# A second output bank and one bank fewer for exponential tiles in the first attention, with both stage borders rearranged

**Profiler page.** One profiled execution on the slowest core, in us unless ns is written; L12 is line 12 of the kernel. 1 busy time (PEld: TensorE's weight loads), 2 busy tenths in 40 slices (PEclk: granted clock), 3 DMA queues, 4 the chain that ended last, 5 costly groups with the idle time before them and its releaser, 6 DMA issues.

```text
span 1491.7 us, 20278 instructions
## 1 busy us (share of the span) xinstructions
PE 1345.0 (90%) x7712; PEld 884.2 (59%) x7712; DVE 903.8 (61%) x1136; ACT 652.4 (44%) x1179; POOL 587.4 (39%) x576
## 2 busy tenths in 40 slices
PE   5898989898988986699999999998999999999983
PEld 3676767676766764487888888874344444444331
DVE  5487878787878777513232222246777777777640
ACT  3233333333433333324233223325767776767671
POOL 3143434353534344525100103223556756756533
PEclk9899999999999997699999999998999999999986
DMA  6433334343333335031201003305646556545421
GB/s 196 105 99 93 98 89 113 87 111 92 94 107 95 80 96 158 32 124 60 85 1 55 31 0 113 43 12 135 105 82 147 108 93 146 108 94 119 86 59 58
DMA packets 71473, 134.57 MB, mean 90 GB/s; under 512 B 17944, under 2 KB 23456, under 8 KB 71376
## 3 DMA queue, kind: packets, MB, share of 16 engines
q1 hardware_dynamic: 62864, 123.15, 33.5%
q0 software_dynamic: 8224, 9.52, 2.4%
q10 hardware_dynamic: 288, 0.59, 0.2%
HBM read 56.65 MB, written 13.21 MB: 47 GB/s over the span
## 4 chain that ended last, share of the span: by engine, by line
PE 60%; DVE 21%; DMA 6%; POOL 5%; issue 4%; ACT 2%; SPq 2%; ACTq 0%; POOLq 0%; DVEq 0%
PE ps L25 12%; PE ps L26 11%; PE ps L27 11%; DVE a_PT L196 6%; PE ps L1046 6%; PE ps L1057 6%; DVE a_mx L370 5%; PE ps L281 5%; DVE a_rsum L385 3%; PE ps L242 3%; PE ps L261 2%; PE ps L1027 1%; DMA a_QKS<-a_mrow 1%; DMA a_recips<-recips_rows 1%; DMA a_flat<-sums_rows 1%
## 5 line engine op out<-in xcount | busy, mean ns | idle before, releaser
L1139 DVE TENSOR_REDUCE a_mx<-ps 128x2 f32<-128x1024 f32 x248 | 299.6, 1222 | 98.0 <-PE ps L1027 98.0
L1104 ACT ACTIVATE a_PT<-ps 128x512 f32<-128x512 f32 x512 | 273.0, 595 | 109.6 <-PE ps L1046 109.3
L196 POOL TENSOR_TENSOR a_PT<-a_PT 128x256 f32<-128x256 f32 (+1 forms) x128 | 149.1, 1194 | 273.8 <-PE ps L281 273.8
L1046 PE MATMUL ps<-a_QKS 49*128 49x512 f32 x512 | 198.7, 465 | 16.0 <-ACT a_PT L1104 8.4
L689 DVE TENSOR_TENSOR m_g_lo<-m_g,m_g_hi 128x512 fp32r<-128x512 f32 x64 | 47.3, 739 | 257.4 <-ACT m_g_hi L642 257.0
L1027 PE MATMUL ps<-a_QKS 48*128 48x512 f32 x496 | 190.2, 470 | 5.9 <-DMA a_QKS<-a_srcM 2.9
L1046 PEld LDWEIGHTS ps<-a_QKS 49*128 49x128 f32 x512 | 83.2, 191 | 175.7 <-ACT a_PT L1104 118.3
L370 DVE TENSOR_REDUCE a_mx<-ps 128x1 f32<-128x512 f32 x256 | 163.2, 679 | 29.1 <-PE ps L242 28.8
L331 ACT ACTIVATE a_PT<-ps 128x512 f32<-128x512 f32 x256 | 137.6, 593 | 71.2 <-PE ps L261 71.1
L637 ACT ACTIVATE m_g<-ps,m_b_col 128x512 f32<-128x512 f32 x64 | 44.1, 689 | 230.5 <-PE ps L27 230.4
L1057 PE MATMUL ps<-a_PT,a_V 128*32 128x512 f32 x1024 | 139.6, 618 | 0.2 <-ACT a_PT L1104 0.2
(11 more groups left out here) (141 smaller groups left out, 2607.2 us busy)
## 6 DMA issues: line engine op xcount, KB each, us to landing
a_QKS<-a_srcM SPq DMA_DIRECT2D x128, 128.0 KB, 4.9
a_QKS<-a_srcA SPq DMA_DIRECT2D x126, 96.0 KB, 2.1
a_QKS<-a_srcB SPq DMA_DIRECT2D x126, 96.0 KB, 2.2
a_QKS<-a_srcC SPq DMA_DIRECT2D x126, 96.0 KB, 2.2
a_stage<-hT SPq DMA_DIRECT2D x32, 256.0 KB, 2.9
m_stage<-w SPq DMA_DIRECT2D x16, 512.0 KB, 5.2
a_QKS<-a_srcA SPq DMA_DIRECT2D x64, 128.0 KB, 4.6
a_recips<-recips_rows POOLq DMA_DIRECT2D x32, 256.0 KB, 3.8
```

The costliest lines, as they stand in the source:

```text
L196: eng.tensor_tensor(PT[:, head, 0:width], PT[:, head, 0:width], PT[:, head, width:2 * width], ALU.add).then_inc(step_sem, 1)
L1046: pe.matmul(psum[:, bank, :], QKS[rows, slot, pair, L + kt * P:L + (kt + 1) * P], QKS[rows, slot, pair, 0:L], start=True, stop=True).then_ ...
L1104: act.activation(PT[:, kt, 2 * a + pair, :], psum[:, c.piece % ST_BANKS, :], ACT.Exp, scale=SCALE).then_inc(ring_done, 1)
L1139: dve.tensor_reduce(mx[:, v % 2, q, pair:pair + 3:2], psum[:, bank:bank + 2, :], AX_X, ALU.max).then_inc(gen_released, 1)
```

**Old kernel.**

- median of three runs: 1495.94 us
- the profiled execution: 1493.56 us, span 1491.7 us
- PE busy: 1345.0 us (90%)
- DVE busy: 903.8 us (61%)
- ACT busy: 652.4 us (44%)
- POOL busy: 587.4 us (39%)
- mean granted TensorE clock: 0.946 of full speed

**Reference program.**

```python
# stage 1, cross attention of 256 latent rows over 256 + 256 keys, 16 heads of 32
residual = latents                                   # (8, 256, 512)
h = concatenate([x, latents], axis=1)
q = latents @ q_w + q_b
kmat, v = split(h @ kv_w + kv_b)
attn = softmax(where(mask, q @ kmat.T / DH, -inf))   # for each head
attn_out = attn @ v
attn_out = attn_out @ out_w + out_b + residual
# stage 2, MLP
out = rmsnorm(attn_out, postnorm_w)
x = gelu(out @ mlp_w1 + mlp_b1) @ mlp_w2 + mlp_b2 + residual   # hidden width 2048
# stage 3, attention over channels first data: 256 channels, 512 positions, 16 heads of 16
q, k, v = Wq @ x, Wk @ context, Wv @ context         # (8, 256, 512)
out = softmax(q.T @ k * D ** -0.5) @ v               # for each head
y = Wo @ out + bo + x
```

**Patch.** In the first attention the output of a unit goes to one of two banks in turn (2 and 7), and the ring of banks for the exponential tiles shrinks from three to two. The last four units no longer fold their exponentials on VectorE and GpSimd: TensorE sums the four key tiles with 16 matmuls a unit in place of 4. At the first border, the MLP's loads, statistics and first weight splits are spread inside the last four units; its first four transposes use four banks, and its `M1` 0 to 3 stand together between the last products and the last output projection. At the second border, the second projection, the next batch's load, and the row maxima of the first ten score tiles of unit 1 (`SE`) go into the last MLP pass, the last between the halves of its products; the first seven pieces of the ring get banks of their own.

```diff
-    ST_BANKS = 3
+    ST_BANKS = 2
     GEN = (3, 4, 5, 6)
-    OBANK = 7
+    OBANK = (2, 7)
     PT_HEADS = 2 * HPG
+    DIRECT = UNITS - 4
...
-            out += [("ADD", u - 1, 0)] * (j == 1 and u > 0)
+            out += [("ADD", u - 1, 0)] * (j == 1 and 0 < u <= DIRECT)
...
-    END = [("AV", UNITS - 1, 0), ("AV", UNITS - 1, 1), ("ADD", UNITS - 1, 0), ("AV", UNITS - 1, 2),
-           ("N", UNITS - 1, 0), ("OUT", B - 1, 0), ("OUT", B - 1, 1)]
+    END = [("AV", UNITS - 1, 0), ("AV", UNITS - 1, 1), ("AV", UNITS - 1, 2), ("N", UNITS - 1, 0), ("OUT", B - 1, 0), ("OUT", B - 1, 1)]
...
+    def obank(u):
+
+        return OBANK[u % 2]
...
                     pe.wait_ge(exp_done, PIECES * (u + 1))
                     if u == 0:
                         pe.wait_ge(ones_ready, 1)
-                    else:
-                        pe.wait_ge(o_scaled, u)
-                if x == 2:
+                    elif u > 1:
+                        pe.wait_ge(o_scaled, u - 1)
+                if x == 2 and u < DIRECT:
                     pe.wait_ge(added, 2 * (u + 1))
                     pe.wait_ge(added_pool, 2 * (u + 1))
-                for kt in ((0, 1), (2, 3), (0,))[x]:
+                bank = obank(u)
+                for kt in ((0, 1), (2, 3), (0,) if u < DIRECT else range(KT))[x]:
                     for j in range(HPG):
                         rows = slice(j * D, (j + 1) * D)
                         pt = PT[:, (HPG * u + j) % PT_HEADS, kt * LAT:(kt + 1) * LAT]
                         f0 = g * P + j * D
                         if x < 2:
-                            mm = pe.matmul(psum[rows, OBANK, 0:LAT], V[:, b % 2, kt, f0:f0 + D], pt,
+                            mm = pe.matmul(psum[rows, bank, 0:LAT], V[:, b % 2, kt, f0:f0 + D], pt,
                                            start=(kt == 0), stop=(kt == KT - 1), skip_group_check=True)
                         else:
-                            mm = pe.matmul(psum[rows, OBANK, LAT:2 * LAT], ones[:, :], pt,
-                                           start=False, stop=True, skip_group_check=True)
+                            mm = pe.matmul(psum[rows, bank, LAT:2 * LAT], ones[:, :], pt, start=False,
+                                           stop=(u < DIRECT or kt == KT - 1), skip_group_check=True)
...
-                dve.reciprocal(rsum[:, :], psum[:, OBANK, LAT:2 * LAT]).then_inc(recip_done, 1)
+                dve.reciprocal(rsum[:, :], psum[:, obank(u), LAT:2 * LAT]).then_inc(recip_done, 1)
                 dve.wait_ge(recip_done, u + 1)
-                dve.tensor_tensor(oscaled[:, :], psum[:, OBANK, 0:LAT], rsum[:, :],
+                dve.tensor_tensor(oscaled[:, :], psum[:, obank(u), 0:LAT], rsum[:, :],
...
+    def t_bank(k):
+
+        return k if k < FT else k % 2
...
-                if k >= 2:
+                if k >= FT:
                     pe.wait_ge(t_lo, k - 1)
+                if k == 2:
+                    pe.wait_ge(*before.even)
+                if k == 3:
+                    pe.wait_ge(before.gens[0], before.gens[1] - 2)
                 for i in range(TT):
-                    mm = pe.transpose(psum[:, T_BANK[k % 2], i * P:(i + 1) * P],
+                    mm = pe.transpose(psum[:, t_bank(k), i * P:(i + 1) * P],
                                       xt[:, i, x * P:(x + 1) * P], ident[:, :])
                 mm.then_inc(t_filled, 1)
-            if kind == "M1":
+            if kind in ("M1", "M1a", "M1b"):
...
-                if k == 1:
-                    pe.wait_ge(before.gens[0], before.gens[1] - 2)
-                for ft in range(FT):
+                for ft in range(FT) if kind == "M1" else (range(2) if kind == "M1a" else range(2, FT)):
                     mm = split_product(pe, psum[:, M1_BANK[k % 2], :], W1_hi[c][:, ft, fs], W1_lo[c][:, ft, fs],
                                        nT_hi[:, ft, :], nT_lo[:, ft, :], ft == 0, ft == FT - 1)
-                mm.then_inc(m1_filled, 1)
-            if kind == "M2":
+                if kind != "M1a":
+                    mm.then_inc(m1_filled, 1)
...
+    HEAD_BANK = (0, 1, 0, 1, 2, 3, 2)
+    HEAD_PIECES = len(HEAD_BANK)
...
-    EARLY = [(0, i) for i in range(NST // 2)]
+    EARLY = [(0, i) for i in range(NST // 2)] + [(1, i) for i in range(AHEAD // 2)]
...
+            "load next x": [("XL", 1, 0)],
+            "project 1": [("Q", 1, 0), ("K", 1, 0)],
+            "ones": [("ONES", 0, 0), ("SPLIT", 1, 0), ("STACK", 1, 0)],
+            "values": [("VE", 0, 0), ("VE", 0, 1), ("X", 1, 0), ("X", 1, 1)]}
     for e, (u, i) in enumerate(EARLY):
         HEAD[f"early {e}"] = [("SE", u, i)]
-    HEAD["project 1"] = [("Q", 1, 0), ("K", 1, 0), ("SPLIT", 1, 0)]
-    HEAD["values 0"] = [("VE", 0, 0)]
-    HEAD["max"] = [("M", 0, 0), ("STACK", 1, 0)]
-    HEAD["values 1"] = [("VE", 0, 1), ("XL", 1, 0)]
+    HEAD["max"] = [("M", 0, 0)]
     HEAD["zeros"] = [("ZERO", 0, 0)]
-    HEAD["next x"] = [("X", 1, 0), ("X", 1, 1)]
-    HEAD["ahead"] = [("S", 1, i) for i in range(AHEAD)]
 
     def step(u):
 
...
-            if c.piece >= ST_BANKS:
-                pe.wait_ge(ring_done, c.piece - ST_BANKS + 1)
-            elif c.piece == 2:
-                pe.wait_ge(before.gelu_done, 63)
+            if c.piece < HEAD_PIECES:
+                if c.piece in (2, 3):
+                    pe.wait_ge(ring_done, c.piece - 1)
+                if c.piece in (4, 5):
+                    pe.wait_ge(before.gelu_done, 63 + c.piece - 4)
+                if c.piece == 6:
+                    pe.wait_ge(ring_done, 5)
+                return HEAD_BANK[c.piece]
+            pe.wait_ge(ring_done, max(c.piece - ST_BANKS + 1, HEAD_PIECES))
             return c.piece % ST_BANKS
+
+        def ring_turn(c):
+
+            if HEAD_PIECES <= c.piece < HEAD_PIECES + ST_BANKS:
+                pe.wait_ge(early_read, len(EARLY))
+            return ring_bank(c)
...
+    def unit(u, *inside):
+        part = first_parts[1 + u]
+        at = [s[0] for s in part].index("M") + 1
+        out.append((first, part[:at]))
+        m(*inside)
+        out.append((first, part[at:]))
+
+    unit(28, ("L", 0, 0))
+    m(("C", 0, 0), ("N", 0, 0))
+    unit(29, ("N", 0, 1), ("WL", 0, 0))
+    m(("ROOT", 0, 0))
+    unit(30, ("WL", 0, 1))
+    m(("W", 0, 0))
     out.append((first, first_parts[32]))
-    av0, av1, add, av2, norm, out0, out1 = [[s] for s in first_parts[33]]
-    out.append((first, av0 + av1 + add))
-    m(*[("T", 0, x) for x in range(4)], ("W", 0, 2), ("M1", 0, 0))
-    out.append((first, av2 + norm))
-    m(("M1", 0, 1), ("M1", 0, 2), ("M1", 0, 3))
+    m(("W", 0, 1), ("WL", 0, 2))
+    m(*[("T", 0, x) for x in range(4)])
+    out.append((first, first_parts[33][:4]))
+    m(("W", 0, 2), *[("M1", 0, x) for x in range(4)])
     m(("WL", 0, 3))
-    out.append((first, out0 + out1))
+    out.append((first, first_parts[33][4:]))
     EARLY = 4
-    HOOKS = {(1, 0): ["load x"], (2, 0): ["split x"], (4, 0): ["load w"], (6, 0): ["split w", "fixed 0"],
-             (7, 0): ["project"], (8, 0): ["fixed 1"], (12, 0): ["ones"]}
-    for e, slot in enumerate([(10, 0), (10, 2), (11, 0), (11, 2), (12, 2), (13, 0), (13, 2), (14, 0)]):
-        HOOKS.setdefault(slot, []).append(f"early {e}")
-    HOOKS[14, 2] = ["project 1", "values 0", "max"]
-    HOOKS[15, 0] = ["values 1", "zeros"]
-    HOOKS[15, 2] = ["next x", "ahead"]
+    HOOKS = {(1, 0): ["load x"], (2, 0): ["split x"], (4, 0): ["load w"], (5, 0): ["load next x"],
+             (6, 0): ["split w", "fixed 0"], (7, 0): ["project"], (8, 0): ["fixed 1"], (9, 0): ["project 1"],
+             (10, 0): ["ones"], (10, 2): ["early 0"], (10, 3): ["early 1"], (11, 2): ["early 2"],
+             (11, 3): ["early 3"], (12, 2): ["early 4"], (12, 3): ["early 5"], (13, 2): ["early 6"],
+             (13, 3): ["early 7"], (14, 1): ["early 8"], (14, 2): ["early 9", "values"], (15, 0): ["early 10"],
+             (15, 1): ["max", "early 11", "zeros"], (15, 2): ["early 12"]}
...
+            if p == 3 and (f, 1) in HOOKS:
+                m(("M2a", p, f))
+                z(*HOOKS[f, 1])
+                m(("M2b", p, f))
+            else:
+                m(("M2", p, f))
             z(*HOOKS.get((f, 2), []) * (p == 3))
-            if f + 2 < 16 and not (p == 0 and f + 2 < EARLY):
+            if p == 3 and (f, 3) in HOOKS:
+                m(("M1a", p, f + 2))
+                z(*HOOKS[f, 3])
+                m(("M1b", p, f + 2))
+            elif f + 2 < 16 and not (p == 0 and f + 2 < EARLY):
                 m(("M1", p, f + 2))
```

More of the change, by code:

```diff
@@ L27, in split_product @@
     return pe.matmul(out, w_lo, m_hi, start=False, stop=last)
-A0Done = namedtuple("A0Done", "projected stacked slots pt_free v_even out_read y_stored exps recips gens")
+A0Done = namedtuple("A0Done", "projected stacked slots pt_free v_even out_read y_stored exps recips even gens")
 def attention0(nc, ctx, psum, ident, latents, hT, mask, w_q, w_k, w_v, w_out, b_qkv, b_out, y_mid):
@@ L475, in attention0 @@
```

(80 more changed lines are left out.)

4 lines of the change are left out of this document (1 added, 3 removed).

**Estimate beforehand.** TensorE was taken to set the pace, busy 90% of the span. Gains of 1 us in the middle, 10 us at the first border and 8 us at the second sum to 19 us: 1496 less 19 is 1477 us, between 1463 and 1491.

**Effect.** Change in run time: -0.97%.

The changed kernel took 1483.07 us (median of ten runs, 1476.96 to 1490.41) and the kernel before 1497.53 us (ten runs, 1492.1 to 1506.11). The ratio is 0.9903, with a 95% interval of 0.9876 to 0.9929: 14.5 us faster.

A forecast was written before the change was run, and what follows sets the result against it.

The forecast's parts named there:

- The first border: From first attention to MLP: 10 us idle time and 3 us slow clock back, less 3 us for 48 matmuls: 10 us.
- The middle: Middle of the first attention: scaled-output waits, 16.9 us in 20, mostly come back as waits for ScalarE's exponentials; 1 us gain.
- The second border: From last MLP pass to second attention: earlier loading and splitting of the next batch returns 6 us idle, 2 us clock: 8 us.
- The way to the other side: First attention's 28 full units: two-bank ring costs 1 us or more in nearly each; 30 us lost, 1508 us; slower: 0.07.

**Why the prediction was right, and where its terms were off.**

It forecast 1477 us (1463 to 1491) and a faster kernel; 1483.07 us were measured. It took 18 us from the two borders of the stages and 1 us from the middle of the first attention. The pair of traces gives 13.0 us at the borders and 2.8 us in the middle. That the sum came near is in part luck, as terms that were too high and too low met in it.

**The main cause of the gain.** It is that TensorE sums the key tiles of the last four units itself, where VectorE and GpSimd had folded them. In those units TensorE has no projections left to fill its waits, and it stood 9.2 us before folds and 4.1 us before transposes that queued behind a fold. The kernel before with this part alone took 0.996 of its time (0.9931 to 0.9989), which is 6.0 us (1.6 to 10.3), and its stretch from unit 27 to the second MLP pass fell from 163.1 to 152.2 us. The changed kernel with the folds put back lost 7 us (ratio 0.995 in place of 0.9903), and that stretch was again 163.1 us; as the rearranged order puts the MLP's first products behind the last fold (a wait of 7.59 us), this loss may hold more than the price of the folds. So this part brings 6 to 7 of the 14.5 us, within those intervals. The rearranged MLP items and transposes at this border add 3.6 us by traces (152.2 to 148.6 us, with one output bank and a ring of three in both).

**Folds on both engines at once take longer.** In the kernel before, the timeline of the two engines for units 28 and 29 reads (start us, length us):

```profile
563.33 3.92 POOL L196 TENSOR_TENSOR a_PT<-a_PT 128x512 f32<-128x512 f32 x4 [12.21 <-PE ps L281]
568.00 1.96 DVE L196 TENSOR_TENSOR a_PT<-a_PT 128x512 f32<-128x512 f32 x4
...
582.40 4.96 POOL L196 TENSOR_TENSOR a_PT<-a_PT 128x512 f32<-128x512 f32 x4
583.22 4.41 DVE L196 TENSOR_TENSOR a_PT<-a_PT 128x512 f32<-128x512 f32 x4
```

VectorE's four folds take 1.96 us when GpSimd is done, and 4.41 us when the two overlap; GpSimd's take 3.92 and 4.96 us. Overlapped, both are done 5.23 us after the first began, not much sooner than the 5.88 us of the two apart. TensorE's wait for them was 1.95 us in the first case and 4.04 us in the second. The page "SBUF — State Buffer" of the Trainium skill, section "SBUF: two separate sides", says that VectorE and GpSimd share a pair of ports under an exclusive lock, which a VectorE instruction with two SBUF inputs needs against a GpSimd instruction that reads SBUF; these rows agree with it, as the two engines save little by folding at the same time.

**The first border: near in size, by a sum with errors.** It was said that 10 us of idle time and 3 us of slow clock come back, less 3 us for the added matmuls: 10 us. The two traces give 8.7 us (10.5 us less idle, 1.8 us more busy time), and another trace of the same code at this border 12.6 us (150.6 us). The matmuls were priced too low: a row of the profile counts each of these float32 matmuls twice, so 48 more are 96 rows. The sums of units 28 to 30 took 2.44, 1.93 and 2.99 us against 1.07, 1.08 and 1.08 us before, and those of unit 31 1.91 us against 0.64 us: 5.4 us more, not 3 us. As TensorE's busy time grew by only 1.8 us, the faster clock gave back about 3.6 us (an estimate, the difference of the two), near the 3 us of the sum. And the sum held no price of the smaller ring at this border.

**What the smaller ring cost there.** With one output bank and a ring of three banks, the changed kernel took 0.9902 of the time before, as fast as with two and two (0.9903), and its border stretch was 148.6 us. With a ring of two it took 152.3 us with one output bank, and 150.6 and 154.4 us in two traces with two. TensorE's idle time in it was 15.5 us with three banks in the ring and 18.0, 18.4 and 19.7 us with two, so the smaller ring goes with 2.5 to 4.2 us more idle time, by single traces. The longest wait with two and two, 5.71 us for the exponentials in both traces, is not that price, as most of it is only moved: with one output bank the value products stand for the scaled output at the same place, 3.05 us with three banks in the ring and 3.50 us with two, and the wait for the exponentials that follows is 0.36 and 0.78 us. What differs is when the next head's scores begin: 27.2 us after the reciprocal of unit 27 with three banks (581.20 less 554.00 us), and 29.2 to 30.2 us after it in the three traces with a ring of two. ScalarE's timeline of the changed kernel shows what is ahead of them there:

```profile
579.07 0.51 ACT L340 ACTIVATE a_OT_hi<-a_oscaled,a_bias 128x256 fp32r<-128x256 f32 x1 [8.38 <-DVE a_oscaled L392]
579.60 1.28 ACT L636 ACT_TABLE_LOAD   x1
...
580.89 0.20 ACT L636 ACTIVATE m_root<-m_mean 128x4 f32<-128x4 f32 x1
581.12 1.28 ACT L336 ACT_TABLE_LOAD   x1
...
582.41 1.08 ACT L336 ACTIVATE a_PT<-ps 128x512 f32<-128x512 f32 x2
...
583.06 1.28 PE L265 MATMUL ps<-a_QKS 98*128 98x256 f32 x4 [5.71 <-ACT a_PT L336]
```

The scaled output waits behind the MLP's statistics on VectorE, and then the square root puts two table loads (1.28 us each) in front of the exponentials. With only two banks, both halves of the next head's scores wait for all of it; with three banks, where the exponentials began at 581.54 us, the first half was written before them, at 581.20 us, and only the second stood until 582.20 us. The page "ScalarE: Activation LUTs" of the Trainium skill, section "What ACT_TABLE_LOAD costs", gives 1283 ns for a load and 2.66 us for a whole switch. The load agrees; the two switches and the root took 2.81 us here together, not over 5 us, so the measurement decides.

**The middle: right that little comes back, wrong in the reason.** It was said that of the waits for the scaled output only 1 us returns, since ScalarE's two exponentials would hold the next head's scores. Of 13.6 us of such waits in this stretch 2.8 us returned (455.9 to 453.2 us; 453.1 and 452.5 us in two more traces with two output banks), and waits for exponentials were only 1.2 us. What took the rest was mainly a new wait of the output projection for the low part of the scaled output (9.1 us in 6 turns) and matmuls that ran 3.9 us longer at a granted clock of 0.95 in place of 0.96. With the projection moved two heads later that wait vanished, but the waits for the exponentials rose from 1.2 to 9.4 us, VectorE's folds took 10.4 us longer, and the stretch grew to 457.5 us. So the new wait can't be won back by this move; what it costs by itself, and what sets this stretch's length in the end, stays open.

**The second border: the term that was sized twice too large.** It was said that 6 us of idle time and 2 us of slow clock return: 8 us. From the last MLP pass to the first output copy the traces show 4.3 us: 3.9 us of idle time (7.0 to 3.2 us) and 0.4 us of busy time. What went is above all TensorE's wait for the splitting of the next batch, 4.57 us in the kernel before:

```profile
1017.66 0.80 PE L25 MATMUL ps<-a_X_hi,a_W_hi 128*128 128x512 f32 x1 [4.57 <-POOL a_X_lo L1164]
```

What is left after the change is nearly all one wait, of 2.91 us, which stood nowhere in the sum, here with VectorE's rows around it:

```profile
996.55 2.48 DVE L709 TENSOR_TENSOR m_res<-ps,m_res 128x512 f32<-128x512 f32 x4
998.94 1.22 DVE L1154 TENSOR_REDUCE a_mx<-ps 128x2 f32<-128x1024 f32 x1
...
1000.25 0.47 PE L1070 MATMUL ps<-a_QKS 49*128 49x512 f32 x1 [2.91 <-issue]
```

The first score tile needs a bank that the last early maxima still use, and VectorE takes them only after the MLP's four output tiles; 998.94 plus 1.22 us is 1000.16 us. The timed runs do not confirm this border: with it undone the kernel took 0.9903 (0.9879 to 0.9927) all the same. By traces it is worth 4 to 5 us. So of the 14.5 us only the 6 to 7 of the direct sums are shown in the time, and the rest is assigned by traces only.

**The way to the other side.** A loss of 1 us in each full unit from the smaller ring did not come: with one output bank, the middle took 455.8 us with a ring of two and 456.0 us with a ring of three.

**What to carry to other kernels.**

At the end of a stage, where projections no longer fill TensorE's queue, work that was moved off TensorE to save its time may be cheaper on TensorE again: ask unit by unit whether it is the engine that has slack. A wait that is taken away in a steady loop may uncover the next one in program order; before its sum is counted as gain, look at what each engine does next, here the projection behind the products. A shorter ring was free here as long as other work stood between two turns of it, and waits came up where that work was moved away or where the engine that empties it had other work first.

**What the runs showed that was not expected.**

- The second attention's 31 units, the same steady code in all kernels, took 425.3, 430.4, 431.7, 432.6, 435.1, 436.0, 437.2 and 437.6 us in the eight traces, with a granted clock of 0.97 to 0.99. In the shortest, with the folding kept, TensorE was busy 405.3 us at a clock of 0.99; in one of the longer (435.1 us, with one output bank and a ring of three) it was busy 412.8 us at 0.97: 7.4 us of busy time and 2.4 us of idle time. The MLP stretch from the second to the fourth pass took 178.7 us before and after. One trace cannot price a change of 5 us by the whole span; cut at the same work, the middle repeated within 0.15 us in four kernels with one output bank.
- Less idle time in the middle came with a slightly lower granted clock. In the four traces with one output bank the middle's TensorE rows were busy 417.3 to 417.9 us, and in three with two banks 421.2 to 423.9 us.
